# Second attention: when the softmax sums, the output and the query copy are worked, and on which engine

### What is the reference?

```python
q = _split_heads(query_modal @ Wq.T + bq)
k = _split_heads(key_value_modal @ Wk.T + bk)
v = _split_heads(key_value_modal @ Wv.T + bv)
scores = jnp.einsum('bhnd,bhmd->bhnm', q, k) * scale
attn = jax.nn.softmax(scores, axis=-1)
x = jnp.einsum('bhnm,bhmd->bhnd', attn, v)
x = x.transpose(0, 2, 1, 3).reshape(query_modal.shape)
return x @ Wo.T + bo
```

### What was edited?

The unit "sums" moves from index 2 to index 1 of the steps, "out" from 5 to 8, and VectorE's copy of the next queries into qst from 6 to 9. The "rows" unit of step 10 is formed ahead of the value products of that step. The matmuls with own are replaced by three GpSimd operations (mask, add, scale); VectorE keeps only the reciprocal. The constant own becomes a mask of 128 x 224.

```diff
--- before.py
+++ after.py
@@ -487,7 +487,7 @@
         self.wvT, self.bvc = tile("wvT", [P, C], "L1_W_vT"), tile("bvc", [P, P], "L1_b_v")
         self.wo_plain, self.bo = tile("wo_plain", [P, C], "L1_W_oT_plain"), tile("bo", [P, C], "L1_b_o")
         self.woT = tile("woT", [P, 2, C], "L1_W_oT")
-        self.sel, self.own = tile("sel", [P, 2, P], "sum_rows"), tile("own", [P, 2, P], "own_rows")
+        self.sel, self.own = tile("sel", [P, 2, P], "sum_rows"), tile("own", [P, 4 * T], "own_rows")
         self.own_pair = tile("own_pair", [P, H * T], "pair_rows")
 
     def load(self, sync):
@@ -1124,7 +1124,8 @@
         mx, nmx, mrest = sp.sb("mx", [PW, NTH, NPAIR]), sp.sb("nmx", [PW, NPAIR]), sp.sb("mrest", [PW, NPAIR])
         mparts = sp.sb("mparts", [PW, 3, NPAIR], BF16)
         sums = sp.sb("sums", [P, 2, 2, T])
-        recip, attn = (sp.sb(n, [P, 2, T]) for n in ("recip", "attn"))
+        mine, recip, attn = (sp.sb(n, [P, 2, T]) for n in ("mine", "recip", "attn"))
+        picked = sp.sb("picked", [P, 2, 2, T])
 
         psS = sp.ps("psS", [P, 2, 2, 512])
         psO = sp.ps("psO", [P, 512])
@@ -1134,8 +1135,8 @@
         s_kw, s_kl, s_mid, s_kp, s_hi = early.s_kw, early.s_kl, early.s_mid, early.s_kp, early.s_hi
         s_free = [sp.sem(f"free{r}") for r in range(BANKS)]
 
-        s_full, s_qm, s_qs, s_mp, s_S, s_exp, s_PV, s_ou, s_rc, s_dm, s_set = (
-            sp.sem(n) for n in ("full", "qm", "qs", "mp", "S", "exp", "PV", "ou", "rc", "dm", "set"))
+        s_full, s_qm, s_qs, s_mp, s_S, s_exp, s_PV, s_ou, s_pick, s_mine, s_at, s_dm, s_set = (
+            sp.sem(n) for n in ("full", "qm", "qs", "mp", "S", "exp", "PV", "ou", "pick", "mine", "at", "dm", "set"))
 
         def ring(b):
 
@@ -1145,14 +1146,14 @@
             for j in range(NCH):
                 if keys and j < NTH:
                     units[j].append(("keys", j))
-                if ends and j == 2:
+                if ends and j == 1:
                     units[j].append(("sums", 0))
                 if maxima:
                     units[j] += [("max", m + r) for r in range(MAXIMA[j])]
                     m += MAXIMA[j]
                 if maxima and 0 <= j - VALUES < 6:
                     units[j].insert(PLACE, ("values", j - VALUES))
-                if ends and j == 5:
+                if ends and j == 8:
                     units[j].append(("out", 0))
                 if maxima and j == 10:
                     units[j].append(("rows", 0))
@@ -1330,14 +1331,11 @@
                                                     start=True, stop=True)
                     elif kind == "sums":
                         pe.wait_ge(s_ou, b)
-                        for part, pick in enumerate((sel, own)):
-                            for r in range(2):
-                                last = nc.tensor.matmul(
-                                    R[:, PW * part:PW * part + PW].rearrange("p (s t) -> p s t", s=2),
-                                    pick[:, r, :], sums[:, :, r, :], start=(part == 0 and r == 0), stop=(r == 1),
-                                    skip_group_check=True)
+                        for r in range(2):
+                            last = nc.tensor.matmul(R[:, 0:PW].rearrange("p (s t) -> p s t", s=2),
+                                                    sel[:, r, :], sums[:, :, r, :], start=(r == 0), stop=(r == 1))
                     elif kind == "out":
-                        the_unit(b, "sums").read(pe)
+                        pe.wait_ge(s_at, b)
                         for s in range(2):
                             last = nc.tensor.matmul(R[64 * w:64 * w + T, 0:C], attn[:, s, :], woT[:, s, :],
                                                     start=(s == 0), stop=(s == 1))
@@ -1363,7 +1361,7 @@
                                                     start=True, stop=True)
                         last.then_inc(s_S, 1)
                     waiting = list(units[j])
-                    if j < 10 and waiting:
+                    if j != NCH - 1 and waiting:
                         form(waiting.pop(0))
                     if (j > 0 and has(b, 0, B - 1)) or (j == 0 and has(b, 1, B)):
 
@@ -1473,6 +1471,8 @@
                 units = units_of(b)
                 for j in range(NCH):
                     if j == 0 and has(b, 1, B):
+                        if has(b, 2, B):
+                            dve.wait_ge(s_mine, b - 1)
                         dve.wait_ge(s_PV, NCH * b)
                         v.tensor_copy(sums[:], psO[:, 0:2 * GW].rearrange("p (s r t) -> p s r t", s=2, r=2)
                                       ).then_inc(s_ou, 1)
@@ -1498,10 +1498,7 @@
                             v.reduce_max(mx[:, i, p:p + 1], R[0:PW, 0:KT], axis=AX_X).then_inc(freed, 1)
                         elif kind == "sums":
                             v.reciprocal(recip[:], R[:, 0:PW].rearrange("p (s t) -> p s t", s=2)
-                                         ).then_inc(s_rc, 1)
-                            dve.wait_ge(s_rc, b)
-                            v.tensor_tensor(attn[:], R[:, PW:2 * PW].rearrange("p (s t) -> p s t", s=2), recip[:],
-                                            ALU.mult).then_inc(freed, 1)
+                                         ).then_inc(freed, 1)
                         elif kind == "out":
                             t = k - 1 if u == 0 else k
                             rows = slice(64 * w, 64 * w + T)
@@ -1527,7 +1524,7 @@
                             dve.wait_ge(s_dm, at + 4)
                             v.tensor_tensor(mparts[:, 2, :], mrest[:], mparts[:, 1, :], ALU.subtract
                                             ).then_inc(s_mp, 1)
-                    if j == 6 and has(b, -1, B - 2):
+                    if j == 9 and has(b, -1, B - 2):
                         if has(b, 1, B):
                             dve.wait_ge(s_S, NCH * b)
                         dve.wait_ge(s_qm, b + 2)
@@ -1548,7 +1545,21 @@
 
             def body(k, u):
                 b, w = 2 * k + u, 1 - u
+
+                def own_rows():
+
+                    pool.wait_ge(s_ou, b)
+                    nc.gpsimd.tensor_tensor(picked[:], sums[:], own[:].rearrange("p (s r t) -> p s r t", s=2, r=2),
+                                            ALU.mult).then_inc(s_pick, 1)
+                    pool.wait_ge(s_pick, b)
+                    nc.gpsimd.tensor_tensor(mine[:], picked[:, :, 0, :], picked[:, :, 1, :], ALU.add
+                                            ).then_inc(s_mine, 1)
+                    the_unit(b, "sums").read(pool)
+                    pool.wait_ge(s_mine, b)
+                    nc.gpsimd.tensor_tensor(attn[:], mine[:], recip[:], ALU.mult).then_inc(s_at, 1)
+
                 if not has(b, -2, B - 3):
+                    own_rows()
                     return
                 for units in units_of(b):
                     for unit in units:
@@ -1562,6 +1573,8 @@
                             pool.wait_ge(s_mid[idx], b + 3)
                             nc.gpsimd.tensor_tensor(kparts[:, idx, 2, :], krest[:, idx, :], kparts[:, idx, 1, :],
                                                     ALU.subtract).then_inc(s_kp[idx], 3)
+                if has(b, 1, B):
+                    own_rows()
                 if isinstance(b, int) and b == -2:
                     pool.wait_ge(s_mask, 1)
                 pool.wait_ge(s_ql[u], 32 * (k + 2))
@@ -1965,18 +1978,17 @@
         s, j, r = h // 8, h // 2 % 4, h % 2
         placed[32 * j + 8 * r:32 * j + 8 * r + HD, s] = woT[HD * h:HD * h + HD]
     a["L1_W_oT"] = placed
-    own, sel = np.zeros((P, 2, P), np.float32), np.zeros((P, 2, P), np.float32)
+    own, sel = np.zeros((P, 2, 2, T), np.float32), np.zeros((P, 2, P), np.float32)
     for j in range(4):
         for r in range(2):
-            for row in range(32 * j + 8 * r, 32 * j + 8 * r + 8):
-                own[row, r, row] = 1
+            own[32 * j + 8 * r:32 * j + 8 * r + 8, :, r] = 1
             sel[32 * j + 16, r, 32 * j + 8 * r:32 * j + 8 * r + 8] = 1
         sel[32 * j + 16, 0, 32 * j + 16:32 * j + 32] = 1
     a["pair_rows"] = np.zeros((P, NPAIR, 2 * T), np.float32)
     for row in range(3 * NPAIR):
         a["pair_rows"][96 + row, row % NPAIR] = 1
     a["pair_rows"] = a["pair_rows"].reshape(P, -1)
-    a["own_rows"], a["sum_rows"] = own, sel
+    a["own_rows"], a["sum_rows"] = own.reshape(P, 4 * T), sel
     pair = np.zeros((6, 2, HD, NPAIR, 2, T), np.float32)
     for r in range(2):
         pair[:, r, :, :, r, :] = 1
```

### What did one profiled run look like?

One profiled execution on the slowest core, in us unless ns is written; L12 is line 12 of the kernel. 1 busy time (PEld: TensorE's weight loads), 2 busy tenths in 40 slices (PEclk: granted clock), 3 DMA queues, 4 the chain that ended last, 5 costly groups with the idle time before them and its releaser, 6 DMA issues. The chain is left out here.

```text
span 1492.8 us, 37799 instructions
## 1 busy us (share of the span) xinstructions
PE 1213.9 (81%) x13724; PEld 776.5 (52%) x13725; DVE 975.4 (65%) x2219; ACT 630.0 (42%) x1023; POOL 435.4 (29%) x376
## 2 busy tenths in 40 slices
PE   4889873794478699999999999999999999935883
PEld 3456552563245455555555555555555555633652
DVE  4466567113686568878778778788788777585333
ACT  2111113342135355555555555555555555622331
POOL 0000004773222233232242242332332422004662
PEclk9899986897589899999999999999999999957997
DMA  7599955895257977787788777878877887030113
GB/s 204 193 312 316 302 141 148 187 221 131 81 145 154 242 141 158 159 160 161 160 158 159 162 162 150 168 155 157 169 161 159 162 157 153 13 85 24 39 39 92
DMA packets 275678, 232.90 MB, mean 156 GB/s; under 512 B 64770, under 2 KB 260618, under 8 KB 275501
## 3 DMA queue, kind: packets, MB, share of 16 engines
q1 hardware_dynamic: 270332, 221.90, 65.5%
q0 software_dynamic: 4480, 8.01, 2.2%
q10 hardware_dynamic: 816, 2.36, 0.5%
HBM read 180.51 MB, written 51.81 MB: 156 GB/s over the span
## 5 line engine op out<-in xcount | busy, mean ns | idle before, releaser
L1498 DVE TENSOR_REDUCE at_mx<-at_psR 112x1 f32<-112x500 f32 x768 | 481.1, 672 | 42.0 <-PE at_psR L1321 19.6
L1421 ACT ACTIVATE at_prob<-at_psS 128x896 f32<-128x896 f32 (+1 forms) x384 | 352.1, 917 | 177.8 <-PE at_psS L1361 173.8
L1321 PE MATMUL at_psR<-all_kst,at_qmx 96*128 96x500 bf16 x768 | 262.0, 383 | 27.3 <-POOL at_qmx L1571 10.4
L1361 PE MATMUL at_psS<-at_qst,all_kst 120*128 120x112 bf16 (+1 forms) x3072 | 217.9, 214 | 8.5 <-DVE at_qst L1513 7.9
L1379 PE MATMUL at_psO<-at_prob,at_val 128*17 128x112 f32 x6144 | 222.9, 263 | 0.6 <-ACT at_prob L1421 0.4
L1361 PEld LDWEIGHTS at_psS<-at_qst,all_kst 120*128 120x128 bf16 (+1 forms) x3072 | 180.7, 100 | 58.6 <-issue 31.0
L1560 POOL TENSOR_TENSOR at_kparts<-at_krest,at_zeros 128x500 bf16<-128x500 f32 x90 | 112.1, 1246 | 331.0 <-DVE at_krest L1491 331.0
L1379 PEld LDWEIGHTS at_psO<-at_prob,at_val 128*17 128x17 f32 x6144 | 125.1, 97 | 126.9 <-issue 105.8
L1437 ACT COPY at_val<-at_psR 128x256 f32<-128x256 f32 (+2 forms) x224 | 73.3, 342 | 224.8 <-PE at_psR L1329 224.8
L1329 PE MATMUL at_psR<-all_c_wvT,at_ctxT 128*128 128x128 f32 (+1 forms) x768 | 122.4, 282 | 16.0 <-DVE at_mx L1498 15.2
L1571 POOL TENSOR_TENSOR at_qmx<-at_qraw,at_qmask 96x896 bf16<-96x896 bf16 x32 | 60.2, 1881 | 253.8 <-DMA at_qraw<-q_parts 245.1
(11 more groups left out here) (264 smaller groups left out, 1478.2 us busy)
## 6 DMA issues: line engine op xcount, KB each, us to landing
all_kst<-k_parts SPq DMA_DIRECT2D x96, 375.0 KB, 6.8
k_parts<-at_kparts SPq DMA_DIRECT2D x270, 125.0 KB
vi_side<-in_ctx SPq DMA_DIRECT2D x32, 768.0 KB, 7.4
vi_ctxT<-in_ctxT SPq DMA_DIRECT2D x16, 1500.0 KB, 8.1
all_kst<-k_parts SPq DMA_DIRECT2D x96, 250.0 KB, 7.3
at_ctxT<-in_ctxT SPq DMA_DIRECT2D x32, 750.0 KB, 4.8
all_kst<-k_parts SPq DMA_DIRECT2D x96, 125.0 KB, 8.1
ff_w<-in_L_w SPq DMA_DIRECT2D x32, 256.0 KB, 6.4
```

The costliest lines, as they stand in the source:

```text
L1321: last = nc.tensor.matmul(R[:, 0:KT], qmx[w][:, PW * p:PW * p + P], kst[w][0:SR, p, KT * i:KT * i + KT], start=True, stop=True)
L1361: last = nc.tensor.matmul(psS[0:n, j % 2, p // 4, PW * (p % 4):PW * (p % 4) + PW], kst[u][:, p, P * j:P * j + n], qst[u][:, PW * p:PW * p ...
L1421: nc.scalar.activation(prob[j % 2][0:n, :].rearrange("p (a q) -> p a q", a=2), psS[0:n, j % 2, :, 0:QW // 2], ACT.Exp).then_inc(s_exp, 1)
L1498: v.reduce_max(mx[:, i, p:p + 1], R[0:PW, 0:KT], axis=AX_X).then_inc(freed, 1)
```

### What were the times without the change?

| what | value |
|---|---|
| time, median of 3 | 1492.15 us (1486.71 to 1492.22) |
| profiled execution, its own time | 1494.61 us |
| span of its profile | 1492.8 us |
| TensorE matmul busy | 1213.9 us (81%) |
| VectorE busy | 975.4 us (65%) |
| ScalarE busy | 630.0 us (42%) |
| GpSimd busy | 435.4 us (29%) |
| VectorE busy in 700 to 800 us | 80.79 us of 100 |
| TensorE matmul busy in 700 to 800 us | 92.69 us of 100 |
| granted TensorE clock in 700 to 800 us | 1.00 |

### What happened to the run time?

Change in run time: -4.1%.

| kernel | median | ratio to before, 95% interval |
|---|---|---|
| before | 1489.78 us (1486.71 to 1492.22) | |
| after | 1428.67 us (1425.81 to 1428.96) | 0.9587 (0.956 to 0.9613) |

A forecast was written before the change was run, and what follows sets the result against it. Steps 0 to 2 were held TensorE's, 3 to 8 VectorE's, 9 to 11 a chain through both. Savings of 0.55 + 0.7 + 0.55 less 0.45 us, 1.35 us over 30 batches, gave 1452 us, range 1434 to 1474.

The forecast's parts named there:

- The copy: Step 6: moving the 0.88 us copy into qst away saves only 0.55 us a batch, as TensorE has little slack.
- The early steps: Steps 0 to 2, TensorE's: removing the own matmuls and moving reciprocal and product saves 0.55 us a batch, not 1.1.
- The output: Step 5: moving out its 0.35 us, with 0.28 us of waiting and the bank wait around it, saves 0.7 us.
- The tail: Steps 9 to 11: copy between parts and write of qst, transpose ahead of value products; 0.45 us a batch lost.
- The number of batches: Second attention: the saving of 1.35 us a batch counts for 30 full batches, 40 us off 1492.
- The way to the slower side: Tail: copy, output and value products queue behind the maxima, against 1.3 us saved; 0.5 us a batch, 1507 us, chance 0.07.

### Why was the prediction wrong?

The prediction said 1452 us with a range of 1434 to 1474 us; measured were 1428.67 us against 1489.78 us before. The direction was right. Every gain was sized too small, and so was the sum: 1.35 us a batch forecast, where the steps of the traces show 2.08 us in the middle of the attention (27.43 us before, 25.35 us after).

**The main cause.** In the middle of a batch TensorE and VectorE hand three PSUM banks to each other, and both are nearly filled. The change took out of these steps work of TensorE and instructions of VectorE for which TensorE had to wait. Part of it now stands behind the last maxima, where both engines waited anyway. TensorE's idle time in step 7 fell from 0.54 us to none, and the step from 2.89 to 2.09 us. With the copy into qst moved behind the last maxima alone the kernel took 1468.62 us against 1492.88 us before on the same chip, 0.61 us a batch in the trace. Taken back one at a time from the changed kernel, the output in step 5 cost 0.60 us a batch (1441.46 us), the own rows on TensorE with their product on VectorE 0.43 us (1442.75 us), the sums in step 2 cost 0.39 us (1435.16 us), and the copy in step 6 cost 0.32 us (1437.76 us).

The parts don't simply add. With the copy's 0.61 us from the old order the four come to 2.03 us, near the 2.08 us of the two traces. With its 0.32 us from the new order they come to 1.74 us: the copy's price hangs on whether it meets GpSimd, and that changed with the rest. By the median times they are 58 and 42 us of the 61 us, each difference good to some us only.

**The copy: the step that failed most.** The prediction said that in step 7 TensorE had little slack, and counted 0.55 us of the copy's 0.88 us. The traces have 2.89 us before and 2.09 us after, 0.80 us; moving the copy alone gave the same 0.80 us in this step. The slack was mis-sized. TensorE did become full, but only at 2.09 us. Its busy time of 92.69 of 100 us before didn't tell this; it rose to 96.89 us after.

Why the copy was worth that much, the prediction hadn't asked. It took its mean of 0.88 us as its work. The trace of before had it at 0.38 us in some batches and 2.01 us in another: it waited until GpSimd was through with the mask product, and ended 0.25 us after it. In the batches in which it kept clear of GpSimd step 7 took 2.37 us, so of the 0.80 us some 0.28 us are the copy itself and 0.52 us the meeting with GpSimd. Moved to step 5 of the changed kernel, ahead of GpSimd, the copy is 0.38 us in every batch and the kernel takes 1423.32 us; left in step 6 it is 2.04 us in a batch where GpSimd came first, and the kernel takes 1437.76 us.

**The early steps.** The prediction counted 0.55 us for own and reciprocal together, since the keys come through TensorE and ScalarE. Steps 1 to 3 gave 0.78 us. Both parts count: with own back on TensorE they are 0.45 us longer, which is the time that its matmuls hold TensorE, and with the sums back in step 2 they are 0.41 us longer. The prediction let TensorE's saving hide that of VectorE, where the first lets everything behind it start earlier and the second takes the reciprocal out from ahead of the maxima.

**The output.** 0.7 us were forecast for step 5, and 0.85 us measured (2.94 to 2.09 us). Put back into step 5, the output restores 2.94 us. That it costs there was right, but the prediction built its sum from VectorE's 0.35 us of work and 0.28 us of waiting. The traces show that the larger part is TensorE's: the output's four matmuls hold it for 0.58 us, and in the changed kernel step 5 leaves it no idle time.

**The tail.** 0.45 us were forecast as the loss from step 8 on, 0.41 us measured (5.55 to 5.96 us). This step held in its size, in part by luck, as it didn't count the output's matmuls, which lengthen step 8 by 0.66 us and shorten TensorE's wait for the maxima's parts in step 10. Of the loss the copy is 0.24 us: with the copy at step 5 the stretch is 5.72 us. With only the output taken out it is 5.72 us as well, so each of the two brings 0.24 us when the other is there. With neither moved but the copy alone there is no loss at all (5.55 us), for VectorE waited 0.39 us there. How much the transpose ahead of the value products costs wasn't run by itself and stays open; two kernels with the copy in step 9 and the output in step 5, one with the old place of the transpose and one with the new, lie 0.17 us apart (5.55 and 5.72 us), but differ in more than that.

**The number of batches.** 30 were counted; the 31 intervals between the sums copies gave 62.3 us, 2.01 us each. A few at both ends gain less than those in the middle. The batch of 27.8 us, from 18 batches in 500 us, was a little long; the trace has 27.4 us.

The way to the slower side, in which copy, output and value products queue behind the maxima for 0.5 us a batch, didn't happen: the tail lost 0.41 us, and the middle, which it called filled by TensorE, gave 1.65 us in steps 5 and 7 alone. Its 0.86 us for the copy is the reciprocal's length; the copy's mean was 0.88 us, which changes nothing in it.

### What carries over to other kernels?

Where two engines hand buffers to each other, look in each step how long either waits for the other, with waits too short for the merged rows, and whose work fills the rest. Here an instruction in the middle cost what it took of TensorE's time (0.45 us for the matmuls with own, 0.58 us for the output's) or what TensorE waited for it, and cost less or nothing where an engine waited anyway. Count the units of work in each step (here steps with three maxima reach 2.09 us, with four 2.59 us) rather than trust a modelled busy share. When the same instruction on the same shape has very different lengths, look at what the other engines do at its end, and move it out of their way: here, into a step with room ahead of GpSimd's operation, which by the traces was still 0.22 us a batch better than behind the last maxima.

### What did the runs show of the hardware?

- A VectorE copy of 96x896 bf16 within SBUF takes 0.38 us alone, up to 2.04 us when a GpSimd tensor_tensor on SBUF runs, and ends 0.25 us after that one's end. If the copy came first, GpSimd's operation took up to 2.13 us in place of 1.88 us (kernel with the copy back in step 6).
- VectorE's maxima over 112x500 fp32 in PSUM took 671 ns on average beside a busy GpSimd and 672 ns without (kernel before).
- TensorE's matmul records overlap: the output's four fp32 matmuls have a length of 0.65 us together, and the next matmul starts 0.58 us after the first of them.
